# Edge loop of a graph-attention layer: where the scores are turned, the order of the sums, and byte keys

### Which function is being tuned?

```python
N, E, DM, H, DFF = 6250, 106250, 512, 8, 256          # DK = 64
q = (h @ Wq).reshape(n, H, DK)
k = (h @ Wk).reshape(n, H, DK)
v = (h @ Wv).reshape(n, H, DK)
e = jnp.einsum('ehd,ehd->eh', k[src], q[dst]) / np.sqrt(DK).astype(np.float32)
m = jax.ops.segment_max(e, dst, num_segments=n)
ex = jnp.exp(e - m[dst])
z = jax.ops.segment_sum(ex, dst, num_segments=n)
attn = ex / z[dst]
a = jax.ops.segment_sum(attn[:, :, None] * v[src], dst, num_segments=n)
...
o = a @ Wo
x = _layernorm(h + o, ln1_g, ln1_b)
f = jax.nn.relu(x @ W1 + b1) @ W2 + b2
return _layernorm(x + f, ln2_g, ln2_b)
```

### Which lines change?

In the edge loop:

- Scores: TensorE turns group `c`'s scores at the end of step `c` (`T` last, behind `n2`), where it was the first thing of the next step, behind `b5`. Turning back (`B`) moves behind `x3 x4`.
- Order of the tiles: `ORDER` (0, 2, 4, 6, 1, 3, 5, 7) goes; tiles come in the order 0 to 7. VectorE weights tiles 2 and 4 instead of the first two in order, ScalarE tiles 0, 1, 3, 5, 6, 7.
- Sums: `b3` comes ahead of `n0`, and so on: sums 0 to 5 stand one place earlier between the early expansions.
- VectorE: the peak difference (`subtract`) comes ahead of `p2 r1` instead of behind them.
- GpSimd: the waits on ScalarE's weightings ahead of the gathers are placed otherwise (all but the last two tiles ahead of gather 0, then one each ahead of gathers 6 and 7).
- Keys: stored and loaded as one byte each instead of bf16, so that the broadcast load of a group is 128 KB instead of 256 KB.

```diff
--- before.py
+++ after.py
@@ -41,7 +41,8 @@
 
 
 def build(nc, x, src, dst, Wq, Wk, Wv, Wo, ln1_g, ln1_b, ln2_g, ln2_b, W1, b1, W2, b2, out):
-    f32, i32, f32r, bf16 = mybir.dt.float32, mybir.dt.int32, mybir.dt.float32r, mybir.dt.bfloat16
+    f32, i32, f32r, bf16, u8 = (
+        mybir.dt.float32, mybir.dt.int32, mybir.dt.float32r, mybir.dt.bfloat16, mybir.dt.uint8)
     ALU, ACT, AX = mybir.AluOpType, mybir.ActivationFunctionType, mybir.AxisListType
     ds = bass.ds
 
@@ -70,7 +71,7 @@
         kv_rows = dram("kv_rows", [N, 2 * DM])
         breaks_rows = dram("breaks_rows", [TILES * H, 132])
         starts_rows = dram("starts_rows", [TILES, P])
-        key_rows = dram("key_rows", [TILES, P], bf16)
+        key_rows = dram("key_rows", [TILES, P], u8)
         run_rows = dram("run_rows", [TILES, FEW])
         parts = dram("parts", [TILES * FEW + 1, W])
         more_parts = dram("more_parts", [TILES * MORE, W])
@@ -117,7 +118,7 @@
             begins = sb("begins", [BROWS, BLOCKS, 132], f32, st)
             breaks = sb("breaks", [BROWS, BLOCKS, 132], f32, st)
             keys = sb("keys", [BROWS, BLOCKS, P], f32, st)
-            keys_b = sb("keys_b", [BROWS, BLOCKS, P], bf16, st)
+            keys_b = sb("keys_b", [BROWS, BLOCKS, P], u8, st)
             row_i = sb("row_i", [BROWS, 1], i32, st)
             row_key = sb("row_key", [BROWS, 1], f32, st)
             most_f = sb("most_f", [P, 1], f32, st)
@@ -855,7 +856,7 @@
             three = lambda name, shape, dt=f32: [sb(f"{name}{i}", shape, dt, st) for i in range(NSLOT)]
             kv = three("kv", [P, GT, 2 * DM])
             q_pair = three("q_pair", [P, 2 * DM], f32r)
-            key_b = three("key_b", [P, GT * P], bf16)
+            key_b = three("key_b", [P, GT * P], u8)
             idx = three("idx", [P, GT + 1], i32)
             expand = [sb(f"expand{h}", [P, GT * P], f32r, st) for h in range(2)]
             prod = three("prod", [P, DM])
@@ -885,9 +886,8 @@
             sums_done, zsum_done, part_ready, pe_turn = sem("sums_done"), sem("zsum_done"), sem("part_ready"), sem("pe_turn")
 
 
-            ORDER = tuple(range(0, GT, 2)) + tuple(range(1, GT, 2))
-            DVE_TURNS, ACT_TURNS = (0, 1), (2, 3, 4, 5, 6, 7)
-            ND, NA = len(DVE_TURNS), len(ACT_TURNS)
+            DVE_TILES, ACT_TILES = (2, 4), (0, 1, 3, 5, 6, 7)
+            ND, NA = len(DVE_TILES), len(ACT_TILES)
             AHEAD, BEHIND = 2, 2
             STEPS = GROUPS + BEHIND
             UNROLL = NSLOT * 2
@@ -978,11 +978,13 @@
                                 g.sem_inc(issue, 1)
                                 g.wait_ge(wv_dve, past * ND)
                                 g.sem_inc(issue, 1)
-                            if n in ACT_TURNS and ACT_TURNS.index(n) % 2 == 0:
-                                g.wait_ge(wv_act, past * NA - NA + (ACT_TURNS.index(n) + 2))
+                                g.wait_ge(wv_act, past * NA - 2)
+                                g.sem_inc(issue, 1)
+                            if n >= GT - 2:
+                                g.wait_ge(wv_act, past * NA + (n + 1 - GT))
                                 g.sem_inc(issue, 1)
                         g.indirect_dma_start(out=kv[a.slot][:, n, :], out_offset=None, in_=kv_rows[:, :],
-                                             in_offset=bass.IndirectOffsetOnAxis(ap=idx[a.slot][:, ORDER[n]:ORDER[n] + 1], axis=0),
+                                             in_offset=bass.IndirectOffsetOnAxis(ap=idx[a.slot][:, n:n + 1], axis=0),
                                              bounds_check=top, oob_is_err=False).then_inc(kv_in[a.slot][n], 16)
 
                     def step(i, k, top):
@@ -1015,7 +1017,7 @@
                                        ACT.Copy).then_inc(idx_ready, 1)
 
                     def weigh(b, m):
-                        n = ACT_TURNS[m]
+                        n = ACT_TILES[m]
                         if m == 0:
                             act.wait_ge(z_ready, b.s + 1)
                         if b.past(1):
@@ -1023,7 +1025,7 @@
                         for h in range(H):
                             cols = slice(h * DK, (h + 1) * DK)
                             last = act.activation(wv[n][:, cols], kv[b.slot][:, n, DM + h * DK:DM + (h + 1) * DK], ACT.Copy,
-                                                  scale=zm[b.slot][:, ORDER[n], h:h + 1])
+                                                  scale=zm[b.slot][:, n, h:h + 1])
                         last.then_inc(wv_act, 1)
 
                     def exps(b):
@@ -1062,8 +1064,7 @@
                 @block.tensor
                 def _(pe):
                     def expand_queries(c, n):
-                        j = ORDER[n]
-                        cols = slice(j * P, (j + 1) * P)
+                        cols = slice(n * P, (n + 1) * P)
                         if n == 0:
                             pe.wait_ge(expand_ready, c.s + 1)
                             pe.sem_inc(pe_turn, 1)
@@ -1098,11 +1099,11 @@
                             pe.wait_ge(pick_ready, b.s + 1)
                             if b.past(2):
                                 pe.wait_ge(part_ready, b.s * 2 - 2)
-                        if n in DVE_TURNS:
-                            pe.wait_ge(wv_dve, b.s * ND + (DVE_TURNS.index(n) + 1))
+                        if n in DVE_TILES:
+                            pe.wait_ge(wv_dve, b.s * ND + (DVE_TILES.index(n) + 1))
                         else:
-                            pe.wait_ge(wv_act, b.s * NA + (ACT_TURNS.index(n) + 1))
-                        pe.matmul(SUMS[b.half][:, :], pick[b.half][:, ORDER[n], :], wv[n][:, :], start=n == 0,
+                            pe.wait_ge(wv_act, b.s * NA + (ACT_TILES.index(n) + 1))
+                        pe.matmul(SUMS[b.half][:, :], pick[b.half][:, n, :], wv[n][:, :], start=n == 0,
                                   stop=n == GT - 1).then_inc(sums_done, 1)
 
                     def cross(b):
@@ -1126,7 +1127,7 @@
                     def step(i, k):
                         a, b, c, e = Group(i, k, 1), Group(i, k, -1), Group(i, k, 0), Group(i, k, -BEHIND)
 
-                        plan = "T e6 B x3 e7 O x4 x5 x6 Z b0 x7 b1 b2 n0 b3 n1 b4 n2 b5"
+                        plan = "e6 x3 x4 B e7 O x5 x6 Z b0 x7 b1 b2 b3 n0 b4 n1 b5 n2 T"
                         for p in plan.split():
                             if p[0] == "e" and e.exists:
                                 sums(e, int(p[1]))
@@ -1140,8 +1141,8 @@
                                 cross(b)
                             if p == "O" and e.exists:
                                 gather_own(e)
-                            if p == "T" and b.exists:
-                                turn_scores(b)
+                            if p == "T" and c.exists:
+                                turn_scores(c)
                             if p == "B" and b.exists:
                                 turn_back(b)
 
@@ -1172,7 +1173,7 @@
                         v.wait_ge(prod_done, c.tiles(n + 1))
                         if n == 0 and c.past(NSLOT):
                             v.wait_ge(below_ready, c.s - (NSLOT - 1))
-                        v.tensor_reduce(out=score[c.slot][:, ORDER[n], :], in_=heads(prod[(c.slot * GT + n) % 3][:, :]),
+                        v.tensor_reduce(out=score[c.slot][:, n, :], in_=heads(prod[(c.slot * GT + n) % 3][:, :]),
                                         axis=AX.X, op=ALU.add).then_inc(score_done, 1)
 
                     def scans(b):
@@ -1225,18 +1226,17 @@
 
                     def weigh(b, n):
 
-                        j = ORDER[n]
                         v.wait_ge(z_ready, b.s + 1)
                         if b.past(1):
                             v.wait_ge(sums_done, b.tiles(n + 1 - GT))
                         v.tensor_tensor(out=heads(wv[n][:, :]), in0=heads(kv[b.slot][:, n, DM:2 * DM]),
-                                        in1=zm[b.slot][:, j, 0:H].unsqueeze(2).to_broadcast([P, H, DK]),
+                                        in1=zm[b.slot][:, n, 0:H].unsqueeze(2).to_broadcast([P, H, DK]),
                                         op=ALU.mult).then_inc(wv_dve, 1)
 
                     def step(i, k):
 
                         a, b, c = Group(i, k, 1), Group(i, k, -1), Group(i, k, 0)
-                        plan = "p0 p1 scans r0 p2 r1 subtract p3 r2 picks p4 r3 w0 expand p5 r4 w1 p6 r5 own p7 r6 r7"
+                        plan = "p0 p1 scans r0 subtract p2 r1 p3 r2 picks p4 r3 w2 expand p5 r4 w4 p6 r5 own p7 r6 r7"
                         for p in plan.split():
                             if p[0] == "p" and p != "picks" and c.exists:
                                 product(c, int(p[1]))
```

### What did one profiled run look like?

The page is one execution under the profiler, slowest core; times in us unless marked ns, Lnnn a source line. Parts: engine busy times, 40 slices in busy tenths (PEclk is TensorE's granted clock), DMA queues, the critical chain, the costliest instruction groups (busy, mean ns, idle before and its releaser), DMA issues. The chain is left out here.

```text
span 2728.2 us, 42822 instructions
## 1 busy us (share of the span) xinstructions
PE 2217.5 (81%) x7863; PEld 1306.9 (48%) x7863; DVE 2283.8 (84%) x5037; ACT 1666.5 (61%) x6103; POOL 1480.7 (54%) x1612
## 2 busy tenths in 40 slices
PE   3999999588888888888888888888884587778785
PEld 2877888344444444444444444444442244444443
DVE  6998777588888888888888888888884498888896
ACT  1333333288888888888888888888883033333333
POOL 2111111576556566566565565565650188888886
PEclk9999999699999999999999999999997599999998
DMA  5545555699999999999999999999983233333332
GB/s 137 192 176 186 192 192 188 255 376 344 342 345 342 343 343 342 343 343 341 345 341 343 348 337 346 344 341 345 342 299 88 70 119 123 117 117 117 118 129 71
DMA packets 250504, 690.49 MB, mean 253 GB/s; under 512 B 36808, under 2 KB 53365, under 8 KB 250379
## 3 DMA queue, kind: packets, MB, share of 16 engines
q0 software_dynamic: 145488, 498.99, 51.4%
q1 hardware_dynamic: 104891, 190.37, 19.8%
HBM read 604.00 MB, written 111.48 MB: 262 GB/s over the span
## 5 line engine op out<-in xcount | busy, mean ns | idle before, releaser
L1025 ACT ACTIVATE wv<-kv,zm 128x64 f32<-128x64 f32 x5040 | 1225.1, 338 | 11.6
L984 POOL DMA_INDIRECT kv<-kv_rows,idx x840 | 839.0, 999 | 546.6 <-DVE wv L1232 315.1
L1105 PE MATMUL bank<-wv,pick 128*128 128x512 f32 x1680 | 856.6, 605 | 211.4 <-DVE wv L1232 206.4
L1161 DVE TENSOR_TENSOR prod<-kv,bank 128x512 f32<-128x512 f32 x840 | 563.3, 671 | 30.2 <-PE bank L1077 24.6
L1175 DVE TENSOR_REDUCE score<-prod 128x8 f32<-128x512 f32 x840 | 551.9, 666 | 0.0
L1076 PE MATMUL bank<-q_pair,expand 128*128 128x512 f32 x840 | 517.4, 616 | 26.6 <-DMA q_pair<-q_pairs,idx 21.4
L1105 PEld LDWEIGHTS bank<-wv,pick 128*128 128x128 f32 x1680 | 291.6, 189 | 401.9 <-DVE wv L1232 260.0
L1077 PE MATMUL bank<-q_pair,expand 128*128 128x512 f32 x840 | 334.8, 399 | 0.0
L562 POOL DMA_INDIRECT row_of<-starts_rows,tile_i x49 | 49.0, 1001 | 402.6 <-DVE tile_f L483 402.6
L1076 PEld LDWEIGHTS bank<-q_pair,expand 128*128 128x128 f32 x840 | 160.3, 191 | 153.4 <-issue 130.0
L1077 PEld LDWEIGHTS bank<-q_pair,expand 128*128 128x128 f32 x840 | 161.2, 192 | 106.8 <-issue 98.9
(11 more groups left out here) (224 smaller groups left out, 3447.7 us busy)
## 6 DMA issues: line engine op xcount, KB each, us to landing
parts<-part_sb SPq DMA_DIRECT2D x105, 264.0 KB
key_b<-key_rows SPq DMA_DIRECT2D x105, 256.0 KB, 6.0
kv_rows<-kv_out SPq DMA_DIRECT2D x49, 512.0 KB, 2.6
q_pairs<-q_split SPq DMA_DIRECT2D x49, 512.0 KB, 3.8
kv<-kv_rows,idx POOLq DMA_INDIRECT x840, 6.2
xt<-in_x_dram SPq DMA_DIRECT2D x49, 256.0 KB, 3.8
q_rows<-q_out SPq DMA_DIRECT2D x49, 256.0 KB, 2.5
x_one<-in_x_dram SPq DMA_DIRECT2D x49, 256.0 KB
```

The lines of the kernel that those rows point to most:

```text
L984: g.indirect_dma_start(out=kv[a.slot][:, n, :], out_offset=None, in_=kv_rows[:, :], in_offset=bass.IndirectOffsetOnAxis(ap=idx[a.slot][:, ...
L1025: last = act.activation(wv[n][:, cols], kv[b.slot][:, n, DM + h * DK:DM + (h + 1) * DK], ACT.Copy, scale=zm[b.slot][:, ORDER[n], h:h + 1])
L1105: pe.matmul(SUMS[b.half][:, :], pick[b.half][:, ORDER[n], :], wv[n][:, :], start=n == 0, stop=n == GT - 1).then_inc(sums_done, 1)
L1161: v.tensor_tensor(out=prod[(c.slot * GT + n) % 3][:, :], in0=kv[c.slot][:, n, 0:DM], in1=EXPANDED[(c.slot * GT + n) % NX][:, :], op=ALU.mu ...
```

### What were the times without the change?

| | before |
|---|---|
| time, median of 3 | 2730.78 us (2727.53 to 2765.43) |
| profiled execution, own time | 2730.37 us |
| its span | 2728.2 us |
| TensorE busy | 2217.5 us (81%) |
| VectorE busy | 2283.8 us (84%) |
| ScalarE busy | 1666.5 us (61%) |
| GpSimd busy | 1480.7 us (54%) |
| bytes moved | 690.49 MB, mean 253 GB/s |

### What was expected?

The prediction took the transfers, at 13.6 us a step, to bound the changed loop, above VectorE's 13.3 us: 1.1 us saved in some 103 steps, 113 us, so 2730.8 - 113 = 2618 us, between 2580 and 2690.

### What happened to the run time?

The edit saved 3.7% of the run time.

The changed kernel takes 2622.98 us (median of 4; 2621.47 to 2660.33) against 2729.16 us. The ratio is 0.9625, 95% interval 0.9556 to 0.9695: 3.7% faster. The profiled execution took 2621.47 us, its span 2619.4 us. The executions of these kernels fall in two groups some 40 us apart, with a mean granted clock of about 0.97 and 0.956, and nearly all of that difference lies behind the edge loop; so experiments are compared by executions of the 0.97 group, and by the loop itself, which alone counts for the one experiment (peak difference late again) that gave only executions of the other group.

The account below looks back on a forecast made before the run.

Parts of the forecast that it names:

- VectorE's wait of 1.55 us a step ahead of the first scan is what can be gained: Edge loop, VectorE: nearly all its idle time is one wait for the turned scores, 52.7 us in the 500 us stretch.
- The turn moves ahead of sum 5 and so comes in time: Edge loop, TensorE: the turn, no longer behind sum 5, is covered by two products; about 1.5 us a step off VectorE's chain.
- The sums no longer wait for VectorE's weightings, but that is off the path: Edge loop, head of a group's sums: losing this wait, 67.6 us in the stretch, frees TensorE but is off the path.
- 0.2 to 0.4 us of new wait ahead of the peak difference: Edge loop, VectorE: one reduction left as cover for turning back, which stands behind two expansions; 0.2 to 0.4 us added.
- VectorE alone would give 13.3 us: Edge loop: with the waits removed and added, VectorE's own chain would give about 13.3 us a step.
- The transfers come next, at 13.6 us: Edge loop: 4.91 MB a step with byte keys takes 13.6 us at 361 GB/s, taken as the new step.
- The byte compare costs what the other did: Edge loop, key compare: assumed to cost the same on byte keys as before, so no time added or saved.

### Why the time was right and half of the reasons wrong

The forecast was 2618 us and the kernel took 2623. The gain came out as sized (1.1 us a step forecast, 0.99 measured), but in good part by luck: it was ascribed to a turn of the scores that had not in fact moved, and its size was cut off at a bound by the transfers that does not hold. The cause that the runs show is another.

The main cause is the order of the weightings' delivery. Before, TensorE's first two sums of a group waited for the two tiles that VectorE weights, late in its own order, and everything behind them in TensorE's queue, the turn of the scores included, ran late; VectorE then waited for that turn, so that the step was a round trip of 14.7 us over VectorE, TensorE and VectorE again. The first sums are now fed by ScalarE, which starts as soon as it has the peak difference. That alone, put into the kernel before, took the loop from 1527.7 to 1450.9 us, 77 of the 103 us gained. With VectorE's two weightings back at the head of the sums the changed kernel took 2846.8 us, 224 us more; part of that is a lower granted clock (0.93 in the loop), and part the new place of turning back.

Point by point:

- "VectorE's wait of 1.55 us a step ahead of the first scan is what can be gained": right. It fell from 52.7 to 3.8 us in the 500 us from 1000 to 1500.
- "The turn moves ahead of sum 5 and so comes in time": wrong. The order strings say otherwise: before, the turn followed `b4 n2 b5`, after, it follows `b4 n1 b5 n2`. Sum 5 is ahead of it in both, and the turn at the end of one step and the turn at the head of the next are the same place in TensorE's queue. What moved ahead of expansions is sums 3 to 5, and the turn still follows them all. With sum 5 and the third expansion exchanged ahead of the turn the kernel took 2621.9 us, the same.
- "The sums no longer wait for VectorE's weightings, but that is off the path": this is the step that failed. TensorE stood idle for it for 2 us a step and then ran without a gap up to the turn for 5.8 us. An in-order engine that has no gap between a wait and a late result carries the wait to that result. TensorE's wait for VectorE's weightings (67.6 us in the 500) was the head of the path, and VectorE's wait for the turn (52.7 us) its tail.
- "0.2 to 0.4 us of new wait ahead of the peak difference": undersized, 0.54 us a step (19.4 us in 36 times), as turning back stands behind two expansions. It is now the one wait that VectorE has in every step.
- "VectorE alone would give 13.3 us": its own terms, 14.7 less 1.5 and 0.2 to 0.4 more, give 13.4 to 13.6 us. An undisturbed step takes 13.51 us, 12.97 of VectorE's work and 0.54 of that wait, so VectorE is what now nearly fills the step. The rest up to the mean of 13.70 us is one step in six that is longer (14.2 to 15.4 us), where ScalarE starts late for a reason that is not shown.
- "The transfers come next, at 13.6 us": wrong, though the number fell close to the measured 13.70. With the keys of the changed kernel as bf16 again it took 2624.5 us against 2622.6, and the transfer engines moved 366 instead of 357 GB/s. A share of 0.95 before had been taken for a rate of the step, where it was only what the step asked for. The Trainium skill (Perfetto Trace Analysis, "What 'DMA-bound' means") counts as DMA-bound a kernel that is bound on its DMA engines, on the sequencer that issues for them or, though unlikely, on what SBUF can read. A share of 0.98 here looks like the first and was not it: no product of the stretch waited for a gather.
- "The byte compare costs what the other did": right, 747 ns against 736 ns for 128x1024, and 748 ns with bf16 keys in the changed kernel, so that the type makes no difference. The Trainium skill (VectorE: DVE Perf Modes, "What auto-detection actually checks") has the engine take its mode 2×_2P, two elements a cycle, if a single source and the destination are in SBUF, with outermost dimensions both even or equal. That holds for a byte source as for bf16, and the equal times agree with it.

The peak difference moved up is the second part, and it works only with the first. Alone in the kernel before it made nothing faster (2728.5 against 2724.2 us), because the weightings of VectorE kept their distance from the turn. Taken back in the changed kernel it lengthened the loop by 41.7 us, as then ScalarE's start hangs on it. That is more than the 26.5 us between the delivery alone and the full change. So what else the changed kernel has costs some 15 us as long as the peak difference is late. Probably it is the other order of the sums, as from the second sum to the turn it takes 5.97 us with it and 5.78 us without, but that is not shown: the order of the sums alone was not tried, nor were the tiles in the order 0 to 7. Nor was turning back at its old place in the changed kernel, where 0.54 us a step still wait for it.

### What carries over to other kernels?

When several engines are each 85 to 95% busy and none is full, look for a round trip: follow one late result back through its in-order engine to the last gap, see who ended that gap, and go on until the same event comes again; the stretches must add up to the step. Only an edit that shortens the trip as a whole counts, and an edit that is worth nothing alone, as the peak difference moved up here, can be worth much once another has changed who sends the late result. Compare two order strings by what stands ahead of an item, not by where the item is written, and do not take a high share of the transfer engines for a bound while no engine waits for a transfer.

### What did the runs show of the hardware?

With VectorE's weightings back at the head of the sums the mean granted clock in the loop was 0.93 (1.00 in the kernels before and after). In the step shown below TensorE had idle gaps, the last of 1.13 us, and then in the next 5 us the granted clock was 0.66, that is partly at the lower of its two levels; an expansion's two matmuls took 1.25 and 0.63 us there and 0.80 and 0.40 us at the full clock.

```profile
1210.60:1215.60 5.00, 3.91 (x14) 1.00 0.91 339
1215.60:1220.60 5.00, 4.04 (x7) 0.66 1.00 368
```

```profile
1216.34 1.39 PE L1106 MATMUL bank<-wv,pick 128*128 128x512 f32 x2 [1.13 <-DVE wv L1232]
1216.90 1.25 PE L1077 MATMUL bank<-q_pair,expand 128*128 128x512 f32 x1
1217.95 0.63 PE L1078 MATMUL bank<-q_pair,expand 128*128 128x512 f32 x1
```

The peak differences around it lie 16.21 us apart instead of 15.40, 0.8 us more at the lower clock. The step before has gaps just as long in the same place at a clock of 1.00, and so has the kernel before all through the stretch, so the gap alone does not explain the fall. What does is not shown.
